# The last eight experts tile by tile, with tile 0's second attention among tile 1's experts

## The diff under test

The experts 24 to 31 are computed by tile: units n = 0 to 15, tile 0's eight and then tile 1's eight. The tokens are stationary and gate and up weights move together (256 columns). The hidden values leave with the tokens on the partitions, are multiplied by SiLU and by the token's share in one operation, transposed by TensorE, split, and the down products of a tile's eight units are summed in one PSUM bank, which VectorE adds to `x` once. Splits of the later weights (`w1`, `w2`) are placed among the units. Tile 0's norm C, scores, softmax and values lie among tile 1's units; its exponential is made of two SiLUs and a reciprocal, and the sum of its weights comes from a column of ones beside the values. In D each tile has its own hidden products, transposes and second products (m = 0 to 3 for tile 0, 4 to 7 for tile 1), and tile 1's attention lies between tile 0's hidden products. Buffers that D and C share with earlier stages are laid out anew, and the orders on ScalarE, VectorE and GpSimd follow TensorE's.

```diff
+TOKEN_FROM = 24
+TM = EXPERTS - TOKEN_FROM
+ROWS = TILES * TM
...
+            def rows_gate_up(n):
+                t, e = row_unit(n)
+                if t == 0:
+                    pe.wait_ge(wlo_done, e + 1)
+                if n >= 2:
+                    pe.wait_ge(rh_done, n - 1)
...
+                product(sc[n % 2][:, 0:2 * XD], lambda p, k: xbT[p][:, k, at_tile(t)],
+                        lambda q, k: moe[q][:, split_slot(e), 2 * k * XD:2 * (k + 1) * XD], KC).then_inc(rgu_done, 1)
+            def rows_turned(n):
+                pe.wait_ge(rh_done, n + 1)
...
+                pe.transpose(sc[2 + n % 2][:, 0:P], silu[:, n % 2, P:2 * P], ident[:, :]).then_inc(rturned, 1)
+            def rows_down(n):
...
+                pe.wait_ge(rlo_done, n + 1)
...
+                for i, (p, q) in enumerate(PASSES):
+                    ins = pe.matmul(py[t][:, 0:D], hx[p][:, n % H_SLOTS, 0:P], moe[q][:, split_slot(e), UP:EW],
+                                    start=n % TM == 0 and i == 0, stop=n % TM == TM - 1 and i == 2)
...
+            for n in range(2, ROWS):
+                rows_gate_up(n)
+                if n == TM + 4:
+                    c_scores(0)
+                if n == ROWS - 1:
+                    c_values(0)
+                rows_turned(n - 1)
+                rows_down(n - 2)
+                if n == TM + 3:
+                    x_c(0)
+                if n == ROWS - 2:
+                    c_turned(0)
+            rows_turned(ROWS - 1)
+            rows_down(ROWS - 2)
+            keep_warm(2, 0)
+            rows_down(ROWS - 1)
+            keep_warm(4)
+            x_d(0)
+            keep_warm(3)
+            hidden(0, (0,))
+            x_c(1)
+            hidden(0, (1,))
+            c_scores(1)
             hidden(1)
...
+            hidden(2, (0,))
+            c_turned(1)
+            hidden(2, (1,))
+            c_values(1)
             turned(0)
...
+            hidden(3)
+            x_d(1)
             turned(1)
-            hidden(3)
+            hidden(4)
+            router_second()
             second(0)
             turned(2)
+            hidden(5)
             second(1)
             turned(3)
+            hidden(6)
             second(2)
-            second_last()
+            turned(4)
+            hidden(7)
+            second_raw(3)
+            turned(5)
+            second(4)
+            turned(6)
+            second(5)
+            turned(7)
+            second(6)
+            second_raw(7)
```

ScalarE among the units (each unit has a SiLU and a copy for the upper half):

```diff
+            rows_silu(0)
+            weights_hi(EXPERTS - 2)
+            for n in range(1, TM):
+                rows_silu(n)
+                rows_hi(n - 1)
+                if n == 1:
+                    weights_hi(EXPERTS - 1)
+                if n in (3, 5):
+                    dense_hi(2 + n // 5)
+                if n in (6, 7):
+                    fold(("on_g", "on_b")[n - 6])
+            for n in range(TM, ROWS):
+                if n == TM + 5:
+                    c_silus()
+                if n == TM + 7:
+                    c_turned(0)
+                rows_silu(n)
+                rows_hi(n - 1)
+                if n in (TM, TM + 1):
+                    second_hi(n - TM)
+                if n == TM + 3:
+                    x_c(0)
+            rows_hi(ROWS - 1)
```

More of the change, by code:

```diff
@@ L53 @@
 PASSES = ((0, 0), (0, 1), (1, 0))
[L57 to L58 removed]
+FFN = TILES * E1
+NORMED = ["A", "A", "B0", "B1", "C0", "D0", "C1", "D1"]
+NORMS = ([("A", 2)] + [(n, 1) for n in ("B0", "B1", "C0", "D0", "C1", "H0", "H1", "D1", "H2", "H3")] + [("R", 2)]
+         + [(f"H{m}", 1) for m in range(E1, FFN)] + [(f"O{t}", 1) for t in range(TILES)])
 NORM_NO = {name: n for n, (name, _) in enumerate(NORMS)}
@@ L70 @@
              + ["CK", "RS", "LG"]
-             + ["XC0", "XC1", "CP0", "CP1", "XD0", "XD1"]
-             + [f"Z{e}{h}" for e in range(E1) for h in range(2)])
+             + ["XC0", "SC0", "CP0", "XD0", "XC1", "SC1", "CP1", "Z0", "XD1"]
+             + [f"Z{m}" for m in range(1, FFN)])
 def program(nc, dram):
@@ L101, in program @@
         xbT = pair("xbT", [P, KC, TOK])
-        aq = sb("aq", [P, KC, D])
+        with ExitStack() as head:
+            aq = sb("aq", [P, KC, D], F32, head)
+            half_line(head)
+            ak_hi, av_hi = (sb(f"{n}_hi", [P, KC, D], F32R, head) for n in ("ak", "av"))
+            with ExitStack() as raw:
+                cw = {n: sb(f"{n}_raw", [P, KC, D], F32, raw) for n in ("ak", "av")}
+            ak_lo, av_lo = (sb(f"{n}_lo", [P, KC, D], F32R, head) for n in ("ak", "av"))
+        cbelow, cabove = (sb(n, [P, P]) for n in ("cbelow", "cabove"))
+        sb("under_aq", [P, 2 * P])
+        xdT = pair("xdT", [P, KC, TOK])
+        xcT = sb("xcT", [P, KC, TOK])
+        cp, cpT = (sb(n, [P, TILES, P]) for n in ("cp", "cpT"))
         half_line()
[L104 to L107, removed]
         ak, av = [ak_hi, ak_lo], [av_hi, av_lo]
@@ L487, in x_hi, with dense_hi @@
                                ACT.Copy).then_inc(sem, 1)
-            for e in range(EXPERTS):
+            def dense_hi(n):
+                act.wait_ge(w1_in, 16 * E1)
+                act.activation(w1[0][:, n, :], wd_raw["w1"][:, n, :], ACT.Copy).then_inc(wd_hi, 1)
+            for e in range(TOKEN_FROM):
                 act.wait_ge(g_done, e + 1)
@@ L528, in _, with c_silus @@
                                ACT.Copy).then_inc(xc_out, 1)
[L529 to L533, removed]
+            def c_silus():
+                act.wait_ge(cneg_done, 2)
+                scores = bank_of("SC0")[:, 0:P]
+                act.activation(cbelow[:, :], scores, ACT.Silu, bias=cneg[:, 0:1]).then_inc(csilu_done, 1)
+                act.activation(cabove[:, :], scores, ACT.Silu, bias=cpos[:, 0:1], scale=minus_one[:, 0:1]).then_inc(csilu_done, 1)
@@ L554, in relu, with normalise @@
[L554 to L564, removed]
+            def normalise(m):
+                at = NORM_AT[f"H{m}"]
+                act.wait_ge(shift_done, m + 1)
+                if m >= 4:
+                    act.wait_ge(job_done, done_value(f"Z{m - 4}"))
+                act.activation(z[:, m % 4, :], hidden_bank(m)[:, :], ACT.Identity, scale=rstd[:, at:at + 1],
+                               bias=shift[:, at:at + 1]).then_inc(z_done, 1)
@@ new lines, in relu @@
+            def relu(m):
+                act.wait_ge(job_done, done_value(f"Z{m}"))
+                if m >= 4:
+                    act.wait_ge(*((ax_lo, split_no(m - 4) + 1) if m % 4 < E2S else (second_done, m - 3)))
+                for c in range(HC1):
+                    k = m % E1 * HC1 + c
+                    act.activation(a32[:, m % 4, c, :], bank_of(f"Z{m}")[:, c * P:c * P + P], ACT.Relu,
+                                   scale=vec["ln_g"][:, k:k + 1], bias=vec["ln_b"][:, k:k + 1]).then_inc(a32_done, 1)
@@ L566, in _ @@
+            rows_hi(ROWS - 1)
+            act.activation(warm[:, 1:2], neghalf[:, 0:1], ACT.Exp).then_inc(warm_done, 1)
+            x_hi("XD0", xdT, 0, xd_hi)
+            second_hi(2)
+            x_c(1)
+            c_exp()
+            c_turned(1)
             normalise(0)
+            relu(0)
             normalise(1)
+            x_hi("XD1", xdT, 1, xd_hi)
+            normalise(2)
+            relu(1)
+            normalise(3)
             act.wait_ge(dlog_done, 1)
             act.activation(dex[:, :, 0:E1], dlog[:, :, 0:E1], ACT.Exp).then_inc(dex_done, 1)
[L570 to L573, removed]
+            relu(2)
@@ L575, in _, with measured @@
+            normalise(4)
+            relu(3)
+            normalise(5)
+            relu(4)
+            normalise(6)
+            relu(5)
+            normalise(7)
+            relu(6)
+            relu(7)
         @block.vector
         def _(dve):
-            def moments(name, src, ready=None):
+            def measured(name, src, ready=None):
                 n, k = NORM_AT[name], dict(NORMS)[name]
@@ L846, in _ @@
-            dve.wait_ge(dlogits_done, TILES)
-            steps[0] = 1
-            step(dve.tensor_reduce(dneg[:, :], dlogits[:, :, :], AX_X, ALU.max, negate=True), d_step)
-            dve.tensor_tensor(dlog[:, :, 0:E1], dlogits[:, :, :], over(dneg, E1), ALU.add).then_inc(dlog_done, 1)
-            dve.wait_ge(dex_done, 1)
-            for t in range(TILES):
-                ins = dve.max(dtop[:, t, :], dex[:, t, :])
-            step(ins, d_step)
-            step(dve.memset(dtop[:, :, 2:8], -5.0), d_step)
@@ new lines, in router_shift, with router_weights @@
+                dve.wait_ge(dlogits_done, TILES)
+                steps[0] = 1
+                step(dve.tensor_reduce(dneg[:, :], dlogits[:, :, :], AX_X, ALU.max, negate=True), d_step)
+                dve.tensor_tensor(dlog[:, :, 0:E1], dlogits[:, :, :], over(dneg, E1), ALU.add).then_inc(dlog_done, 1)
+            def router_weights():
+                dve.wait_ge(dex_done, 1)
+                for t in range(TILES):
+                    ins = dve.max(dtop[:, t, :], dex[:, t, :])
+                step(ins, d_step)
```

(200 more changed lines are left out.)

367 lines of the change are left out of this document (187 added, 180 removed).

## The computation

```python
x = x + tanh(g_xattn[0]) * attention_16_heads(_layernorm(x), ctx)           # "A"
x = x + tanh(g_ffn[0]) * moe(_layernorm(x))            # "B": 32 experts, top 8
x = x + tanh(g_xattn[1]) * attention_1_head(_layernorm(x), ctx)             # "C"
x = x + tanh(g_ffn[1]) * ffn(_layernorm(x))            # "D": 4 experts, top 2
# one of the 32 experts, 128 wide:
y = (u * silu(g)) @ dw.T ; acc = acc + y * w_e[:, None]
# D: h 256 -> 512 -> 256, each expert with its own layer norm
hid  = relu(layer_norm(einsum('bsd,edh->bseh', h, w1), ln_g, ln_b))
out  = layer_norm(sum(top2_w * einsum('bseh,ehd->bsed', hid, w2)), on_g, on_b)
```

## Where the time went without the edit

| | before |
|---|---|
| device time, median of 3 | 170.57 us (168.97 to 183.47) |
| the profiled execution's own time | 168.21 us |
| its span on the slowest core | 166.3 us (cores: 164.2 to 166.3) |
| granted TensorE clock, mean of a core | 0.991 to 1.0 |
| TensorE matmul / weight load busy | 153.5 us (92%) / 141.9 us (85%) |
| VectorE busy | 113.9 us (68%) |
| GpSimd busy | 106.2 us (64%) |
| ScalarE busy | 97.2 us (58%) |

### One profiled run, no edit

One profiled execution on the slowest core, in us unless ns is written; L12 is line 12 of the kernel. 1 busy time (PEld: TensorE's weight loads), 2 busy tenths in 40 slices (PEclk: granted clock), 3 DMA queues, 4 the chain that ended last, 5 costly groups with the idle time before them and its releaser, 6 DMA issues.

```text
span 166.3 us, 3397 instructions; the slowest of 8 cores (164.2 to 166.3 us)
## 1 busy us (share of the span) xinstructions
PE 153.5 (92%) x1186; PEld 141.9 (85%) x1186; DVE 113.9 (68%) x309; ACT 97.2 (58%) x237; POOL 106.2 (64%) x79
## 2 busy tenths in 40 slices
PE   7799698999999999999999999999899699999980
PEld 7589686788999899999999999999887589778960
DVE  0427768766364787777777777798845787988574
ACT  3037449999838476666666669842747126359400
POOL 2016799990858688888888888999177652220011
PEclk9999999999999999999999999999999999999999
DMA  4999999005053475877797569400000000000001
GB/s 114 259 310 318 307 357 310 30 4 191 0 189 66 149 293 193 280 227 255 253 282 224 192 195 317 190 0 0 4 0 2 0 0 0 4 2 0 0 0 63
DMA packets 6064, 23.20 MB, mean 140 GB/s; under 512 B 800, under 2 KB 1056, under 8 KB 5792
## 3 DMA queue, kind: packets, MB, share of 16 engines
q1 hardware_dynamic: 5904, 22.74, 41.5%
q10 hardware_dynamic: 144, 0.26, 0.6%
HBM read 22.73 MB, written 0.26 MB: 138 GB/s over the span
## 4 chain that ended last, share of the span: by engine, by line
PE 63%; ACT 14%; DVE 11%; POOL 4%; DMA 3%; issue 3%; DVEq 0%; ACTq 0%; POOLq 0%
PE sc L942 27%; PE ring L942 9%; ACT probs L400 7%; PE py L942 7%; PE ring L936 6%; PE py L1226 3%; DMA ctxT<-in_ctxT 3%; DVE stats L583 3%; PE py L1036 2%; PE sc L949 2%; POOL wq_lo L344 1%; ACT moe_hi L392 1%; POOL rstd L324 1%; POOL moe_lo L332 1%; PE sc L936 1%
## 5 line engine op out<-in xcount | busy, mean ns | idle before, releaser
L332 POOL TENSOR_TENSOR moe_lo<-moe_raw,moe_hi 128x768 fp32r<-128x768 f32 x32 | 59.0, 1849 | 8.9 <-ACT moe_hi L392 7.9
L324 POOL TENSOR_TENSOR rstd<-ve,neghalf 128x1 f32<-128x1 f32 (+1 forms) x18 | 11.1, 617 | 40.9 <-DVE ve L588 36.8
L942 PE MATMUL sc<-xbT_hi,moe_hi 128*128 128x256 f32 x126 | 35.4, 281 | 0.4 <-POOL moe_lo L332 0.4
L392 ACT ACTIVATE moe_hi<-moe_raw 128x768 fp32r<-128x768 f32 x32 | 27.5, 859 | 13.4 <-PE ring L942 7.0
L942 PE MATMUL sc<-xbT_lo,moe_hi 128*128 128x256 f32 x126 | 35.0, 278 | 0.0
L942 PE MATMUL sc<-xbT_hi,moe_lo 128*128 128x256 f32 x126 | 35.0, 278 | 0.0
L942 PEld LDWEIGHTS sc<-xbT_hi,moe_hi 128*128 128x128 f32 x126 | 23.7, 188 | 0.6 <-POOL moe_lo L332 0.6
L942 PEld LDWEIGHTS sc<-xbT_lo,moe_hi 128*128 128x128 f32 x126 | 23.8, 189 | 0.0
L942 PEld LDWEIGHTS sc<-xbT_hi,moe_lo 128*128 128x128 f32 x126 | 23.7, 188 | 0.0
L769 DVE TENSOR_TENSOR hx_lo<-sc,hx_hi 128x256 fp32r<-128x256 f32 x32 | 13.6, 424 | 12.7 <-ACT hx_hi L507 12.3
L507 ACT ACTIVATE hx_hi<-sc 128x256 fp32r<-128x256 f32 x32 | 12.0, 374 | 7.4 <-DVE sc L762 7.4
(11 more groups left out here) (215 smaller groups left out, 426.7 us busy)
## 6 DMA issues: line engine op xcount, KB each, us to landing
moe_raw<-in_moe SPq DMA_DIRECT2D x16, 768.0 KB, 5.0
w_raw<-in_w SPq DMA_DIRECT2D x8, 512.0 KB, 7.0
wk<-in_wk SPq DMA_DIRECT2D x4, 256.0 KB, 6.6
wv<-in_wv SPq DMA_DIRECT2D x1, 1024.0 KB, 11.6
wo<-in_wo SPq DMA_DIRECT2D x1, 1024.0 KB, 13.6
wq<-in_wq SPq DMA_DIRECT2D x2, 256.0 KB, 7.7
wq<-in_wq SPq DMA_DIRECT2D x1, 512.0 KB, 8.8
small<-in_rows SPq DMA_DIRECT2D x1, 384.0 KB, 15.0
```

Of the source, the lines that this page charges most:

```text
L324: pool.tensor_tensor(rstd[:, n:n + k], ve[:, n:n + k], neghalf[:, 0:k], ALU.pow).then_inc(rstd_done, 1)
L332: pool.tensor_tensor(moe[1][:, s, :], moe_raw[:, e // 2 % RAW_SLOTS, e % 2, :], moe[0][:, s, :].bitcast(F32), ALU.subtract).then_inc(wlo_d ...
L392: act.activation(moe[0][:, e % SPLIT_SLOTS, :], moe_raw[:, e // 2 % RAW_SLOTS, e % 2, :], ACT.Copy).then_inc(whi_done, 1)
L942: ins = pe.matmul(out, stationary(p, k), moving(q, k), start=k == 0 and n == 0, stop=k == chunks - 1 and n == 2)
```

## Timing with the edit

Change in run time: +1.7%.

| | before | after |
|---|---|---|
| device time, median | 169.16 us (6 runs, 168.84 to 183.47) | 172.40 us (6 runs, 171.55 to 174.67) |
| ratio after / before | | 1.0172, 95% interval 1.0116 to 1.0229 |
| the profiled execution's time / span | 168.21 / 166.3 us | 171.55 / 169.8 us |
| ScalarE busy | 97.2 us | 103.4 us |
| from the first of the last eight experts to the core's end | 66.15 us | 69.10 us |

The change makes the kernel 1.7% slower; the interval lies wholly above 1 and reaches over 2%. The 183.47 and the 174.67 us come from executions in which one die ran slower; the ratio leaves such executions out.

The account below looks back on a forecast made before the run. TensorE was taken to pace the experts, with a serial attention chain behind them and a nearly gapless feed-forward part. About 6.5 us won behind the experts less 5.5 us given back, net about 1 us: 167.6 us, range 163 to 173 us.

Parts of the forecast that it names:

- The gap shrinks from 12 us to some 3: Between last expert and first hidden product: some 3 us instead of 12, as tile 0's attention no longer stands behind the experts.
- tile 1's products start 12.5 us behind the last expert: Feed-forward part: tile 1's attention chain lets its own hidden products start only some 12.5 us behind the last expert.
- Behind the experts 40 us in place of 46.7: Everything after the last expert: 40 us in place of 46.7, about 6.5 us won.
- 19 us of matmuls and transposes are left: Feed-forward part on TensorE: when tile 1's products start, 6.4 of 25 us are done and 19 us left.
- 3 us of new waits: Behind the experts: about 3 us of new waits on top of the 19 us of matmuls and transposes left.
- the tail is near 5 us: End of the kernel: a tail one tile long, near 5 us, against 6.6 us before.
- Sixteen units cost 18.5 us in place of 16.7: Last eight experts: 16 units of 9 matmuls and a transpose, 1.15 us each, 18.5 us in place of 16.7.
- Splits on ScalarE cost 3 us: Between the units: six splits of about a microsecond on ScalarE, each costing about half a microsecond, 3 us.
- Tile 0's attention adds about 1 us of TensorE: Among the units of the last eight experts: tile 0's attention adds about 1 us of TensorE.
- forecast +5.5: Last eight experts: 5.5 us given back by the longer units, tile 0's attention and the splits on ScalarE.
- stalls behind the splits: Rival's units half: every ScalarE split stalls units in full; both stages lose 3 us more, about 174 us; slower-by-over-2% chance 0.19.
- a VectorE that sets the pace of the feed-forward part: Same rival's feed-forward half: VectorE, 0.69 us per lower half, paces instead of TensorE; about 174 us; slower-by-over-2% chance 0.19.

## Afterwards

### Why the prediction was wrong

The main cause of the outcome: the overlap gained 9.7 us, as the gap between the last expert and the first hidden product fell from 11.9 to 2.2 us, but the last eight experts grew from 19.4 to 27.7 us and the feed-forward part with its tail from 34.8 to 39.2 us. 12.6 us were paid for 9.7, and the kernel went from 169.16 to 172.40 us. Three runs take the 12.6 us apart. With tile 0's attention put behind the units they took 23.05 us, so that 3.6 us are the price of the units and 4.7 us that of the attention among them. With one GpSimd subtraction moved behind tile 0's exponential the same stage took 26.47 us, so that 1.24 of the 4.7 us were VectorE held by GpSimd. And with tile 1's attention left out the feed-forward part still took 37.5 us, so that 2.6 us are the price of its form, tile 1's last norm within it included, and 1.7 us that of the attention.

Point by point:

- *The gap shrinks from 12 us to some 3, tile 1's products start 12.5 us behind the last expert.* Right: 2.2 us, and 12.7 us (141.08 us on a core whose last expert ended at 128.41).
- *Behind the experts 40 us in place of 46.7: 19 us of matmuls and transposes are left when tile 1's products start, 3 us of new waits come on top, and the tail is near 5 us.* Measured 41.4 in place of 46.7: 5.3 us won, not 6.5. The work left was counted too low and the waits too high: from tile 1's first product to its end TensorE was busy for 22.4 us and idle for 1.5. Before the change it had been busy for 29.0 us from the first hidden product on, where the forecast had 25 in all. The tail, from TensorE's end on, was 4.9 us, but before the change too: the 6.6 us were counted from 159.69 us, and eight matmuls ran on to 161.42. A price for dividing this part by tile was not in the sum; it is 2.6 us even without any attention.
- *Sixteen units cost 18.5 us in place of 16.7.* The units alone cost 3.6 us more than before, not 1.8. The rate was nearly right, 1.18 us a unit where 1.15 was forecast, which makes 0.5 us in sixteen. Another 0.6 us are waits at two of the transposes, 1.1 us against 0.5 before. The rest lies at the two ends of the stage and was not taken apart.
- *Splits on ScalarE cost 3 us.* Wrong in size. All of these splits were still there when the units took 23.05 us, with 1.1 us of waits on TensorE in all. Moving the split of the second hidden expert's weights away from the first units won nothing (67.97 us from the first unit to the core's end against 67.85). The first wait, 0.8 us, stands at the end of a chain of other splits on ScalarE (0.93 and 0.63 us) and two additions on VectorE (0.87 us).
- *Tile 0's attention adds about 1 us of TensorE.* **This is the step that failed.** It counted TensorE's operations (about 1.6 us by the trace) and no wait. The attention among the units cost 4.7 us: the exponential, built of two SiLUs and a reciprocal, occupies VectorE for 0.94 + 1.56 us, in the same order as the units' own multiply, and TensorE stood still for 1.93 us. Of that, 1.27 us were the multiply being held until GpSimd's subtraction ended. Beside the 1.6 us of work and this wait 1.2 us are left: 0.5 are a wait for a lower half before the second-last unit's down product; the rest was not taken apart.

Together: 2.8 us too little for the stage with the units (forecast +5.5, measured +8.3) and 1.2 us too much for what is won behind it turned a forecast win of about 1 us into a loss of 3. The forecast's own terms for the units add up to 5.8 us, not 5.5. That the stage was missed by no more is luck: the 3 us for splits, which were not lost there, hid most of the 3.7 us by which the attention was counted too low. The range reached to 173 us, but for stalls behind the splits and a VectorE that sets the pace of the feed-forward part; neither was seen. In that part TensorE was busy for 22.4 of the last 23.9 us of its work, VectorE for 19.4.

The form's 2.6 us and the attention's 1.7 us in the feed-forward part depend on which is taken out first: the attention's 2.2 us of TensorE work lie partly in waits that the form opens.

None of the orders tried won the loss back. The best, with the subtraction alone moved, took 67.85 us from the first unit to a core's end, against 66.15 before the change. With the exponential and the values one step later and a split moved as well, the stage became 2.4 us shorter than in the changed kernel, but the gap behind it grew from 2.2 to 3.7 us and a core needed 68.2 us: TensorE then waited 1.5 us for tile 0's last norm. In that run tile 0's chain, and not TensorE, set when its hidden products started.

### What to carry to other kernels

When a serial chain is laid under a stage that another engine paces, price it by what each engine of the chain does in program order in front of that stage's own operations, not by the pacing engine's share: here 1.6 us of TensorE work cost 4.7 us. Dividing a stage by tile has a price of its own, 3.6 us for eight experts and 2.6 us for the feed-forward part here, which the overlap must earn first. Compare stages on a core from a common event, since the slowest core's time carries whatever spread the earlier stages left. And look at more cores than the slowest: the wait of 1.93 us cost two of the eight another 1.0 us, through the clock.

### What the runs showed of the hardware

A VectorE operation with both inputs in SBUF was held until a GpSimd subtraction that reads SBUF ended: a multiply of 128x128 took 1.56 to 1.58 us on all eight cores and 0.29 us once the subtraction was moved; a shift of one element a partition took 2.33 us and, moved clear, 0.15 us. The Trainium skill (SBUF — State Buffer, "Who interferes with whom") says that a VectorE instruction with two SBUF inputs contends with a GpSimd instruction that reads SBUF, and calls the shared pair of ports an exclusive lock; both pairs of numbers agree. The small operation pays most: 2.2 us for one element.

After the wait of 1.93 us the granted clock was 0.50 for some 3 us on 5 of the 24 cores of the three traced runs that keep the wait (the changed kernel and the two without tile 1's attention); the stage took 28.6 to 28.7 us there and 27.7 on the others. In the four traced runs with the subtraction moved or the attention put behind the units it stayed at 1.00 in that stage on all 32 cores; the longest wait of TensorE there was 0.8 us, and one of 1.4 to 1.5 us in the gap behind it, in one of these runs, did not bring the clock down either.

A reciprocal of 128x128 took 0.94 us, unchanged when the GpSimd operation was moved, and one of 128x64 took 0.54 us; a maximum over 128x128 took 0.28 us.

Half as wide is far from half as long on ScalarE: sixteen ReLUs of 256 columns were busy for 7.8 us, thirty-two of 128 columns for 12.0 us. The Trainium skill (ScalarE: Activation LUTs, "Rules for kernel authors") gives about 0.3 us for each activation beside 0.83 ns an element; by it sixteen more of them would cost an estimated 4.8 us, and the trace shows 4.2. Whether this is what makes the feed-forward part by tile longer was not tried alone. In the run without tile 1's attention these ReLUs stand in the chain of waits with 5.1 us, in place of 1.8 before the change; in the changed kernel with 2.4.
